# A decoder layer's causal attention: two pieces of each head's maximum copied by ScalarE and merged by GpSimd, the final maximum taken later

**Profile.** The page is one execution under the profiler, slowest core; times in us unless marked ns, Lnnn a source line. Parts: engine busy times, 40 slices in busy tenths (PEclk is TensorE's granted clock), DMA queues, the critical chain, the costliest instruction groups (busy, mean ns, idle before and its releaser), DMA issues. The chain is left out here.

```text
span 852.4 us, 19205 instructions
## 1 busy us (share of the span) xinstructions
PE 793.0 (93%) x7234; PEld 480.1 (56%) x7235; DVE 549.4 (64%) x1019; ACT 525.1 (62%) x788; POOL 313.4 (37%) x233
## 2 busy tenths in 40 slices
PE   5899999999999999999999796899999999999992
PEld 2367333333333333333332585788888888877871
DVE  4575789999999999999970495873333333212365
ACT  4441687777887787777889486454444444423475
POOL 5040594555433335555550112042333333310153
PEclk9999899999999999999999998999999999999997
DMA  9683244234344443334132697743432222212342
GB/s 298 123 217 141 111 150 137 94 102 137 132 149 150 149 149 116 100 116 172 59 113 112 250 368 179 303 82 63 76 80 74 74 74 74 70 52 66 97 148 98
DMA packets 72647, 111.95 MB, mean 131 GB/s; under 512 B 41725, under 2 KB 56254, under 8 KB 68222
## 3 DMA queue, kind: packets, MB, share of 16 engines
q1 hardware_dynamic: 67422, 93.88, 36.3%
q0 software_dynamic: 4816, 16.65, 5.7%
q10 hardware_dynamic: 336, 0.40, 0.4%
HBM read 66.60 MB, written 32.37 MB: 116 GB/s over the span
## 5 line engine op out<-in xcount | busy, mean ns | idle before, releaser
L169 DVE TENSOR_REDUCE partial<-ring 128x1 f32<-128x512 f32 (+3 forms) x509 | 308.8, 668 | 30.8 <-PE ring L151 21.6
L692 ACT ACTIVATE probs<-scores 128x1024 f32<-128x1024 f32 (+1 forms) x320 | 271.2, 905 | 63.4 <-PE scores L739 32.6
L755 PE MATMUL acc<-probs,values 128*32 128x512 f32 (+3 forms) x1280 | 170.1, 541 | 0.9 <-ACT acc_sb L697 0.7
L1666 DVE TENSOR_TENSOR work<-hid,work 128x512 f16<-128x512 f32 (+1 forms) x112 | 76.1, 682 | 136.3 <-ACT work L1269 112.9
L1264 ACT ACTIVATE hid<-turned 128x512 f32<-128x512 f32 (+1 forms) x112 | 65.3, 583 | 148.9 <-PE turned L1423 117.4
L1448 PE MATMUL ops<-weights,work 128*128 (+1 forms) x1320 | 149.5, 273 | 5.6 <-DVE work L1666 3.0
L151 PE MATMUL ring<-kstack,qstack 48*128 48x512 f16 (+1 forms) x580 | 144.8, 352 | 2.2
L1423 PE MATMUL turned<-mats,weights 128*128 128x256 f16 (+1 forms) x1344 | 144.6, 262 | 2.3 <-DMA mats<-attn 1.2
L1448 PEld LDWEIGHTS ops<-weights,work 128*128 128x128 f16 x1320 | 127.9, 98 | 22.9 <-issue 3.8
L667 POOL TENSOR_TENSOR a_w_in<-a_w_in,w_scale 128x2304 f32<-128x2304 f32 x16 | 64.4, 4027 | 207.2 <-DMA a_w_in<-w_all 207.2
L1423 PEld LDWEIGHTS turned<-mats,weights 128*128 (+1 forms) x1344 | 122.6, 98 | 21.3 <-issue 4.0
(11 more groups left out here) (201 smaller groups left out, 714.4 us busy)
## 6 DMA issues: line engine op xcount, KB each, us to landing
a_w_in<-w_all SPq DMA_DIRECT2D x16, 1152.0 KB, 7.9
w_split_d<-a_w_out SPq DMA_DIRECT2D x16, 1152.0 KB, 5.6
weights<-w_split_d SPq DMA_DIRECT2D x6, 2048.0 KB, 20.2
weights<-w_split_d POOLq DMA_DIRECT2D x3, 2048.0 KB, 11.1
qstack<-q_split SPq DMA_DIRECT2D x72, 64.0 KB, 2.6
kstack<-k_split SPq DMA_DIRECT2D x72, 64.0 KB, 2.7
weights<-by_token SPq DMA_DIRECT2D x16, 256.0 KB, 5.5
attn<-xT SPq DMA_DIRECT2D x4, 512.0 KB, 7.6
```

What stands on the lines that cost most here:

```text
L169: return nc.vector.tensor_reduce(out=found[:, places[0]:places[-1] + 1:step], in_=bank[:, 0:WIDTH[n]].rearrange("p (k w) -> p k w", k=len( ...
L692: nc.scalar.activation(probs[:, s % 2, at:at + w], scores[half][:, first:first + w], ACT.Exp, scale=QK_SCALE).then_inc(exp_done, 1)
L755: mm = nc.tensor.matmul(acc[VW * j:VW * (j + 1), QB - w:QB], values[:, h, k0 + j], probs[:, s % 2, at:at + w], start=first, stop=last)
L1666: nc.vector.tensor_tensor(hid[:, parity, 1, chunks, 0:w], hid32[:, b % 2].rearrange("p (j n) -> p j n", n=TW)[:, :, 0:w], hid[:, parity, 0 ...
```

**Timings so far.**

| what | value |
|---|---|
| time, median of 3 runs | 852.23 us (851.64 to 852.59) |
| profiled execution | 854.55 us, span 852.4 us |
| TensorE busy | 793.0 us (93%) |
| VectorE busy | 549.4 us (64%) |
| ScalarE busy | 525.1 us (62%) |
| GpSimd busy | 313.4 us (37%) |
| VectorE's reductions into `partial` (L169) | 308.8 us, x509 |
| ScalarE's exponentials (L692) | 271.2 us, x320 |

**Computes.**

```python
def reference(x, ctx_1024, ...):
    def _L0_attn_ref(x, wq, bq, wk, bk, wv, bv, wo, bo):
        B, S, D = x.shape                      # 1, 2048, 256
        H, Dh = (N_HEADS, D_HEAD)              # 16, 16
        q = (x @ wq + bq).reshape(B, S, H, Dh).transpose(0, 2, 1, 3)
        k = (x @ wk + bk).reshape(B, S, H, Dh).transpose(0, 2, 1, 3)
        v = (x @ wv + bv).reshape(B, S, H, Dh).transpose(0, 2, 1, 3)
        scores = jnp.einsum('bhqd,bhkd->bhqk', q, k) / jnp.sqrt(jnp.float32(Dh))
        causal = jnp.tril(jnp.ones((S, S), dtype=bool))
        scores = jnp.where(causal[None, None], scores, jnp.float32(-jnp.inf))
        attn = jax.nn.softmax(scores, axis=-1)
        out = jnp.einsum('bhqk,bhkd->bhqd', attn, v)
        out = out.transpose(0, 2, 1, 3).reshape(B, S, D)
        return out @ wo + bo
...
    x = _layernorm(x + _L0_attn_ref(x, L0_attn_wq, ...), axis=-1)
    x = _layernorm(x + _L0_xattn_ref(x, ctx_1024, L0_xattn_learnable_matrix), axis=-1)
    x = _layernorm(x + _L0_ffn_ref(x, L0_ffn_shared_w1, ...), axis=-1)
    return x
```

**Change tried.** Piece kind "c" is new: the last tile's pieces of columns 0 and 512, in quads 0 and 2, at the places that held a "w" each. ScalarE copies such a piece from its ring bank to SBUF (`copies`) behind the exponentials of its quad, and frees the bank. When both copies of a head are there, GpSimd takes their elementwise maximum as a + min(max(b - a, 0), 1e30), in three steps, and halves the result three times in the same way, from 512 to 64 columns: twelve steps with a wait between each two. VectorE reduces the 64 columns to two entries of `partial`. The final reduction to `neg_max` moves from behind the last piece (quad 5) to the last ring entry of quad 7, and `partial` has two sets, by the parity of the head, since pieces of the head after next are reduced from quad 6 on. The first head's maximum, found before this stage, is reduced as before. In GpSimd's queue the merge stands between the second and the third step of the weights' work.

```diff
--- before.py
+++ after.py
@@ -85,16 +85,22 @@
 
 
 
-PLACES = (("", "wd", ""), ("ww", "w", "nw"), ("", "ww", ""), ("dw", "w", "w"), ("", "ww", "Fwp"),
+PLACES = (("", "cd", ""), ("ww", "w", "nw"), ("", "cw", ""), ("dw", "w", "w"), ("", "ww", "Fwp"),
           ("", "wn", ""), ("ww", "d", ""), ("ww", "n", "w"), ("qMT", "wd", "nw"), ("", "ww", "wp"))
 OTHERS = {"M": ("max", 1), "F": ("fold", -1), "T": ("turn", -1)}
 (FOLD_AT,) = [s for s, places in enumerate(PLACES) if "F" in "".join(places)]
+COPY_AT = [s for s, places in enumerate(PLACES) if "c" in "".join(places)]
+MAX_BEHIND = 7
+MERGED = 64
+assert len(COPY_AT) == 2
 
 
 def kind_of(n):
     if len(PIECES[n]) > 1:
         return {2: "p", 4: "q"}[len(PIECES[n])]
     ((t, c, w),) = PIECES[n]
+    if t == NT - 1 and c // QB < len(COPY_AT):
+        return "c"
     return "n" if w < QB else "d" if c + w == (t + 1) * P else "w"
 
 
@@ -115,7 +121,7 @@
 def ring_of(h):
 
     def entry(s, x):
-        kind, ahead = OTHERS[x] if x in OTHERS else ("piece", 2 if s in EARLY_QUADS else 1)
+        kind, ahead = OTHERS[x] if x in OTHERS else ("copied" if kind_of(x) == "c" else "piece", 2 if s in EARLY_QUADS else 1)
         return (kind, h + ahead, 0 if x in OTHERS else x)
 
     return [[[y for y in (entry(s, x) for x in place) if 0 <= y[1] < H] for place in places] for s, places in enumerate(DEALT)]
@@ -125,8 +131,12 @@
 RING_END = [("fold", H - 1, 0), ("turn", H - 1, 0)]
 ENTRIES = [x for quads in RING for places in quads for place in places for x in place] + RING_END
 ENTRY_AT = {x: e for e, x in enumerate(ENTRIES)}
-TAKEN = [sum(x[0] != "fold" for x in ENTRIES[0:e + 1]) for e in range(len(ENTRIES))]
-FOLDS = [sum(x[0] == "fold" for x in ENTRIES[0:e + 1]) for e in range(len(ENTRIES))]
+BY_ACT = ("fold", "copied")
+TAKEN = [sum(x[0] not in BY_ACT for x in ENTRIES[0:e + 1]) for e in range(len(ENTRIES))]
+COPIES = [sum(x[0] in BY_ACT for x in ENTRIES[0:e + 1]) for e in range(len(ENTRIES))]
+COPIED = {g: [e for e, (kind, of, _) in enumerate(ENTRIES) if (kind, of) == ("copied", g)] for g in range(1, H)}
+
+MAX_FOUND_AT = {ENTRY_AT[([x for place in RING[g - 1][MAX_BEHIND] for x in place] or [("max", g, 0)])[-1]]: g for g in range(1, H)}
 LAST_PIECE = {g: e for e, (kind, g, _) in enumerate(ENTRIES) if kind == "piece"}
 VFIRST = NT - 5
 FIRST_PIECES = [*range(NPIECE), *EARLY_PIECES]
@@ -160,9 +170,9 @@
     return mm
 
 
-def reduce_piece(nc, X, ALU, bank, partial, n):
-
-    found = partial[:].rearrange("p t b -> p (t b)")
+def reduce_piece(nc, X, ALU, bank, partial, g, n):
+
+    found = partial[:, g % 2].rearrange("p t b -> p (t b)")
     places = [t * NQ + c // QB for t, c, _ in PIECES[n]]
     step = places[1] - places[0] if len(places) > 1 else 1
     assert places == list(range(places[0], places[-1] + 1, step))
@@ -230,7 +240,7 @@
                 kstack = three.enter_context(nc.sbuf_tensor("kstack", [P, NSTACK, S], f16))
                 ident16 = three.enter_context(nc.sbuf_tensor("ident16", [P, 2, P], bf16))
                 hide_keys = three.enter_context(nc.sbuf_tensor("hide_keys", [P, 2, P], bf16))
-                partial = three.enter_context(nc.sbuf_tensor("partial", [P, NT, NQ], f32))
+                partial = three.enter_context(nc.sbuf_tensor("partial", [P, 2, NT, NQ], f32))
                 neg_max = three.enter_context(nc.sbuf_tensor("neg_max", [P, NT], f32))
                 max_row = three.enter_context(nc.sbuf_tensor("max_row", [NT, P], f16))
                 hide_queries = three.enter_context(nc.sbuf_tensor("hide_queries", [P, 2, P], bf16))
@@ -460,13 +470,11 @@
                     dve.wait_ge(piece_ready, m + 1)
                     if m == 0:
                         dve.wait_ge(pool_done, 6)
-                    if m == NPIECE:
-                        dve.wait_ge(first_max_found, 1)
-                    reduce_piece(nc, X, ALU, piece_ps[m % NRING], partial, FIRST_PIECES[m]).then_inc(piece_done, 1)
+                    reduce_piece(nc, X, ALU, piece_ps[m % NRING], partial, m // NPIECE, FIRST_PIECES[m]).then_inc(piece_done, 1)
                     taken += 1
                     if taken == NPIECE:
                         dve.wait_ge(piece_done, NPIECE)
-                        nc.vector.tensor_reduce(out=neg_max[:], in_=partial[:], axis=X, op=ALU.max, negate=True).then_inc(first_max_found, 1)
+                        nc.vector.tensor_reduce(out=neg_max[:], in_=partial[:, 0], axis=X, op=ALU.max, negate=True).then_inc(first_max_found, 1)
                     if taken == NPIECE + 2:
                         dve.wait_ge(first_max_turned, 1)
                         nc.vector.tensor_scalar(max_row[:], qk_ps[1][0:NT, 0:P], QK_SCALE, None, ALU.mult).then_inc(first_max_row, 1)
@@ -592,6 +600,8 @@
         probs = sb("probs", [P, 2, TPQ * QB], f32)
         acc_sb = sb("acc_sb", [P, 2, NQ, QB], f32)
         folded = sb("folded", [P, QB], f32)
+        copies = sb("copies", [P, 2, QB], f32)
+        above = sb("above", [P, QB], f32)
         inv = sb("inv", [P, 2, TPQ, NQ, 1], f32)
         w_in = sb("a_w_in", [P, 2, WU], f32)
         w_out = sb("a_w_out", [P, 2, 2, WU], f16)
@@ -600,8 +610,8 @@
         acc = es.enter_context(nc.psum_tensor("acc", [P, QB], f32))
 
         scores_ready, exp_done = sem("scores_ready"), sem("exp_done")
-        ring_ready, ring_done, fold_copied = sem("ring_ready"), sem("ring_done"), sem("fold_copied")
-        max_found = sem("max_found")
+        ring_ready, ring_done, ring_copied = sem("ring_ready"), sem("ring_done"), sem("ring_copied")
+        max_found, merged, merged_found = sem("max_found"), sem("merged"), sem("merged_found")
         pv_done, acc_copied = sem("pv_done"), sem("acc_copied")
         inv_ready = sem("inv_ready")
         w_loaded = [sem(f"w_loaded{n}") for n in range(2)]
@@ -610,8 +620,8 @@
 
         def wait_taken(engine, e):
 
-            if ENTRIES[e][0] == "fold":
-                engine.wait_ge(fold_copied, FOLDS[e])
+            if ENTRIES[e][0] in BY_ACT:
+                engine.wait_ge(ring_copied, COPIES[e])
             else:
                 engine.wait_ge(ring_done, TAKEN[e])
 
@@ -629,6 +639,9 @@
             first = tiles[0][1]
             assert first + tiles[0][2] == tiles[1][1]
             return first, tiles[0][2] + tiles[1][2]
+
+
+        MERGES = 3 * (QB // MERGED).bit_length()
 
         block = es.enter_context(nc.Block())
 
@@ -660,6 +673,23 @@
 
         @block.gpsimd
         def _(pool):
+            def merge_copies(g):
+
+                at = (g - 1) * MERGES
+                pool.wait_ge(ring_copied, COPIES[COPIED[g][-1]])
+                w = QB
+                while w >= MERGED:
+                    a, b = (copies[:, 0], copies[:, 1]) if w == QB else (copies[:, 0, 0:w], copies[:, 0, w:2 * w])
+                    if w < QB:
+                        pool.wait_ge(merged, at)
+                    nc.gpsimd.tensor_tensor(above[:, 0:w], b, a, ALU.subtract).then_inc(merged, 1)
+                    pool.wait_ge(merged, at + 1)
+                    nc.gpsimd.tensor_scalar(above[:, 0:w], above[:, 0:w], -NEG, 0.0, ALU.min, ALU.max).then_inc(merged, 1)
+                    pool.wait_ge(merged, at + 2)
+                    nc.gpsimd.tensor_tensor(a, a, above[:, 0:w], ALU.add).then_inc(merged, 1)
+                    at += 3
+                    w //= 2
+
             for h in range(H):
                 if h >= 2:
                     pool.wait_ge(w_stored[h % 2], h // 2 * 16)
@@ -669,6 +699,8 @@
                 pool.wait_ge(w_scaled, h + 1)
                 nc.gpsimd.tensor_copy(w_out[:, h % 2, 0], w_in[:, h % 2]).then_inc(w_hi, 1)
                 pool.wait_ge(w_hi, h + 1)
+                if h + 1 < H:
+                    merge_copies(h + 1)
                 nc.gpsimd.tensor_tensor(w_out[:, h % 2, 1], w_in[:, h % 2], w_out[:, h % 2, 0],
                                         ALU.subtract).then_inc(w_lo, 1)
                 if h == 1:
@@ -701,11 +733,20 @@
                 act.wait_ge(ring_ready, e + 1)
                 if h > 0:
                     act.wait_ge(ring_ready, ENTRY_AT["turn", h - 1, 0] + 1)
-                nc.scalar.activation(folded[:], ring[e % NRING][:], ACT.Copy).then_inc(fold_copied, 1)
+                nc.scalar.activation(folded[:], ring[e % NRING][:], ACT.Copy).then_inc(ring_copied, 1)
+
+            def copy_piece(g, i):
+                e = COPIED[g][i]
+                act.wait_ge(ring_ready, e + 1)
+                if i == 0 and g > 1:
+                    act.wait_ge(merged_found, g - 1)
+                nc.scalar.activation(copies[:, i], ring[e % NRING][:], ACT.Copy).then_inc(ring_copied, 1)
 
             for h in range(H):
                 for s in range(NQUAD):
                     exps(h, s)
+                    if s in COPY_AT and h + 1 < H:
+                        copy_piece(h + 1, COPY_AT.index(s))
                     if s == 0 and h > 0:
                         copy_acc(h - 1, NQ - 1)
                     for qb in range(NQ - 1):
```

(23 more changed lines are left out.)

**Outcome.** The edit cost 0.73% of the run time.

The changed kernel takes 858.82 us (857.71 to 859.54, 4 runs) against 852.41 us (851.64 to 853.38, 4 runs) for the kernel before: a ratio of 1.0073, 95% interval 1.0056 to 1.0091. It is 6.4 us slower, where 9 us faster was forecast.

The account below looks back on a forecast made before the run. VectorE was taken to set most of the attention stage's pace; a net 0.95 us a head less work, about two thirds counted (0.6 us a head, 9 us), gave 843.2 us, range 836.5 to 851.

Parts of the forecast that it names:

- VectorE sets most of the pace: Attention stage, 24.1 us a head: VectorE, busy 46 of 50 us, was said to set most of the pace.
- The net saving of 0.95 us a head, two thirds of it real: VectorE, 15 heads: 1.37 us a head removed, short reduction and wait added; net 0.95, about two thirds counted as time.
- 0.6 us a head: Attention stage: the part of VectorE's net saving counted as time saved, 9 us in all; the rest becomes idle time.
- 0.22 us and one more wait of 0.20 us: VectorE, each head: cost added by the 64-column reduction, sized by the neg_max reduction and the idle time behind it.
- ScalarE's copies fit in its gaps: Quads 0 and 2: two copies of 0.60 us fall where ScalarE idles; it rises to about 20.5 us a head.
- The way to the other side: Ring: ScalarE frees copied banks behind both exponentials, TensorE stalls; 0.3 us lost a head, 857 us; slower overall given 0.15.
- 5 to 6 us, no wait: GpSimd's twelve merge steps: 5 to 6 us, ending some 5 us before quad 7 asks, so no wait.

**Why the prediction was wrong.**

**The main cause of the measured loss.** The change made the kernel 6.4 us slower (ratio 1.0073, 1.0056 to 1.0091), and the largest part of it is one added VectorE instruction in a place without slack. Each head, worked through in ten stretches called quads, got a reduction of 64 merged columns (0.21 us), with the final reduction of the maximum (0.22 us) waiting for it, and both stand right ahead of VectorE's reduction of the last piece of quad 7. TensorE needs that piece's PSUM bank for the transposes of the folded sums, and has the second half of the quad's scores queued behind them. These transposes start 0.06 us behind the end of that reduction in both kernels, so every delay of it reaches them; it came 0.25 us later, quad 8 grew from 3.54 to 3.79 us and no other quad of a middle head changed by more than 0.01 us. (In the first head, which has no sums to transpose, a piece takes the bank and quad 8 grows as much.) With only that reduction left out, from the third maximum on, quad 8 went back to 3.54 us and the ratio from 1.0073 to 1.0033. With only the final maximum moved to quad 7 the kernel took 852.73 us against 853.05 us, no difference: one short reduction fits ahead of that piece, while TensorE is still writing it, and two, the second waiting for the first, do not.

**"VectorE sets most of the pace", so that taking work from it saves time: wrong, and the step that failed.** The forecast took it from three rows: VectorE busy 46 of 50 us, no gap in its timeline from quad 6 to quad 9, and 45.7 us in 200 in which TensorE's weight loads waited for it. Two runs disprove it. With VectorE reducing 64 columns in place of 512 of two pieces, and no load put elsewhere, the kernel took 853.01 us against 853.05 us with the pieces in quads 0 and 2, and 852.72 us against 852.82 us with them in quads 8 and 9, where VectorE had had no gap. All quads kept their lengths, and VectorE's saved time became idle time. Where VectorE does have a say, it is by single reductions and not by its total. The transposes of the folded sums are the case that the runs show. They stood 0.27 us behind the matmul ahead of them before the change, 0.50 us after it, and 0.12 us in the last head but one, where VectorE had no piece to reduce for them. So some 0.15 us of waiting was there before the change (an estimate from these spacings), and the change made it longer.

The sum of 45.7 us could not tell this. It read 45.1 us after the change and 46.7 us with the short pieces in quads 8 and 9, whatever VectorE was spared. The part of it that belongs to those transposes is what moved, from 1.6 us (9 times) to 3.5 us (8 times) in 200 us. The Trainium skill, page "Perfetto Trace Analysis", section "Tensor Engine Instruction (MATMUL, LD_WEIGHTS)", says that TensorE can pull weight loads ahead of matmuls in flight and that the end of a matmul in the profile is an estimate. This case's traces fit both: most of the 45.7 us passed beside running matmuls, which are on record for 49.69 of 50 us, and the modelled end of a matmul hid the wait of the transposes before the change.

**The net saving of 0.95 us a head, two thirds of it real: the size was about right on VectorE, worth nothing in time.** VectorE's busy time fell from 184.1 to 173.1 us in 200, which is 22.2 to 21.1 us a head: 1.1 us less. The term "0.6 us a head" is 0 by the runs with less work for VectorE, and 0.25 us a head of loss was added.

**The 64-column reduction "0.22 us and one more wait of 0.20 us": the sizes held, the place was overlooked.** It was booked as a deduction from VectorE's saving. What mattered was who waits for the instruction behind it. The starts of the two short reductions lie 0.24 us apart, and the transposes came 0.25 us late. That the wait came out near 0.20 us is luck: the idle 0.20 us that it was sized by is, in its row, a wait for TensorE.

**ScalarE's copies fit in its gaps: right in the steady state.** With the copies alone in quads 0 and 2 (about 0.6 us each) all quads from the second head on kept their lengths, and with the whole change ScalarE was busy 20.1 us a head, where 20.5 was forecast. With the copies alone the kernel was still slower by a ratio of 1.0014 (1.0002 to 1.0025). In the first head's quads 0 to 2 TensorE's weight loads waited 1.0 us for a copy to free its bank, and those quads took 7.75 us, against 7.15 us with the final maximum moved alone. But the same quads took 7.78 us in the one trace of the kernel before, and 8.74 and 7.77 us in two kernels whose first heads do the same work (the whole change, and the one that leaves the 64-column reduction out later on). So the size of the first head's loss is not settled.

**The way to the other side, "ScalarE frees the copied bank only behind the exponentials, 0.3 us a head, 857 us": near the measured time by luck, for another reason.** In quads 0 and 2 this cost nothing a head. It is real where the ring of banks is tight: with the two copies in quads 8 and 9 the kernel took 856.24 us against 853.05 us (ratio 1.0048, 1.0032 to 1.0064). There a copy started 0.64 us behind the time when VectorE was free for the piece, and TensorE's next entry waited for it.

**GpSimd "5 to 6 us, no wait": undersized, and one wait came of it.** The twelve steps take 8.0 us (194.50 to 202.54 in one head). The steps of 512 columns with two operands took 1.27 to 1.29 us. Scaled from 4.03 us for 2304 columns they would be 0.90 us. In a middle head the result is ready 3.2 us before VectorE asks (202.54, 205.72). In the third head it is late. There the merge starts right behind GpSimd's other work, with no idle time ahead of it, where a middle head has 5.7 us; what came in between is 9.3 us of bias work in the second head (no run left it out, so that this is the reason is argued, not shown). VectorE idles 0.54 us for the result, and that quad 8 grows by 0.64 us more than the others.

**What adds up, and what stays open.** In the two traces the stage grew by 5.1 us: 14 times 0.25 us, 0.64 us in the third head, 0.96 us in the first, of which the last is not settled. The remaining 1.3 us of the measured 6.4 us belong to no quad, and are within what the runs of one kernel differ by (1.7 us for the kernel before). What sets the quads that are longer with pieces was not isolated. Quad 8 takes 3.54 us with pieces and 2.29 us in the last head but one without, quad 9 2.53 and 1.65 us. TensorE's own work on the pieces is one candidate. The other is the way there and back: at six places of a head TensorE starts an entry 0.05 to 0.06 us behind the end of the 0.55 to 0.69 us reduction that frees its bank. No run shortened either of the two.

**What to carry to other kernels.**

An engine that is 92% busy and that another one "waits for" may gain nothing from less work: shorten its work in one cheap run that leaves something out, and see whether any stretch gets shorter, before work is moved to other engines. Then look for single instructions on whose end another engine starts. Where an engine gives back buffers in a fixed order, judge an added instruction by who waits for the one behind it, not by the engine's total; 0.21 us in a place without slack cost more than 1.37 us taken away elsewhere brought. And ask which engine can free a buffer first, since here a copy queued behind a long instruction held its bank though its engine had time to spare.

**What the runs showed of the hardware.**

- The waits of weight loads for VectorE to free a bank were 45.1 to 47.6 us in 200 in all kernels but one (42.2 us with the copies in quads 8 and 9, a slower kernel), while matmuls were on record for 49.2 to 49.9 us of 50. Their sum is no measure of lost time. Nor is the matmuls' busy share one: it was 49.90 of 50 us in that slower kernel.
- A matmul that waits for a bank starts 0.05 to 0.06 us behind the end of the VectorE reduction that frees it (the transposes of the folded sums, in every middle head of all eight traces). The profile can show no idle time ahead of it, since the end of the matmul before is modelled.
- GpSimd's two-operand steps on f32 took about 1.27, 0.73, 0.46 and 0.32 us for 512, 256, 128 and 64 columns, its one-operand steps 0.61, 0.40, 0.29 and 0.24 us. By the slope between them, an estimate, about 0.2 us of each is there whatever the width.
- VectorE's dependent short reductions start 0.24 us apart; an independent reduction starts 0.12 to 0.14 us behind the start of a short one.
